# Moving row maxima ahead of scores, and shares of values by one exponential, in two attentions of a four-layer transformer

## What was changed

Within `a2` and `a3` no operation is added or taken out but one `warm` (a matmul whose result is not read). In both, the second half's `max_scores` 5, 6 and 7 go earlier, so that 6 stands ahead of the first `scores` of that half; VectorE takes all eight maxima ahead of the first half's `take_heads`; `scores` 7 goes ahead of the third `weigh`; and ScalarE copies the first values behind exponential 5 in place of 6. In `a3` the second half's first `max_scores` also go one place ahead of the first half's `scores` 4 to 7, ScalarE's second `stack` goes behind exponential 5, and the second half's first `take_heads` goes ahead of the router's `share`.

```diff
@@ TensorE, third attention
+        a2.max_scores(pe, 1, 5)
         a2.turn_max(pe, 1, 0)
         a2.warm(pe, 1, 1)
-        a2.max_scores(pe, 1, 5)
+        a2.max_scores(pe, 1, 6)
         a2.scores(pe, 1, 0)
         a2.scores(pe, 1, 1)
-        a2.max_scores(pe, 1, 6)
+        a2.max_scores(pe, 1, 7)
         a2.scores(pe, 1, 2)
         a2.turn_heads(pe, 0, 1)
-        a2.max_scores(pe, 1, 7)
         a2.scores(pe, 1, 3)
...
         a2.scores(pe, 1, 6)
+        a2.scores(pe, 1, 7)
         a2.weigh(pe, 1, 2)
-        a2.scores(pe, 1, 7)
         a2.turn_heads(pe, 1, 0)
@@ TensorE, fourth attention
+        a3.max_scores(pe, 1, 0)
         a3.scores(pe, 0, 4)
+        a3.max_scores(pe, 1, 1)
         a3.scores(pe, 0, 5)
-        a3.max_scores(pe, 1, 0)
+        a3.max_scores(pe, 1, 2)
         a3.weigh(pe, 0, 1)
         a3.scores(pe, 0, 6)
-        a3.max_scores(pe, 1, 1)
+        a3.max_scores(pe, 1, 3)
+        a3.scores(pe, 0, 7)
         a3.weigh(pe, 0, 2)
-        a3.scores(pe, 0, 7)
-        a3.max_scores(pe, 1, 2)
+        a3.max_scores(pe, 1, 4)
         a3.turn_heads(pe, 0, 0)
         a3.weigh(pe, 0, 3)
-        a3.max_scores(pe, 1, 3)
+        a3.max_scores(pe, 1, 5)
+        a3.turn_max(pe, 1, 0)
         a3.warm(pe, 1, 1)
-        a3.max_scores(pe, 1, 4)
-        a3.warm(pe, 1, 1)
-        a3.turn_max(pe, 1, 0)
-        a3.max_scores(pe, 1, 5)
+        a3.max_scores(pe, 1, 6)
         a3.scores(pe, 1, 0)
         a3.scores(pe, 1, 1)
-        a3.max_scores(pe, 1, 6)
+        a3.max_scores(pe, 1, 7)
         a3.scores(pe, 1, 2)
         a3.turn_heads(pe, 0, 1)
-        a3.max_scores(pe, 1, 7)
         a3.scores(pe, 1, 3)
...
         a3.scores(pe, 1, 6)
-        a3.weigh(pe, 1, 2)
         f3.turn(pe, 0)
         a3.scores(pe, 1, 7)
+        a3.weigh(pe, 1, 2)
         f3.score(pe, 0)
@@ ScalarE (the same for a2 and a3)
         a3.exponent(act, 1, 5)
+        a3.take_values(act, 1, 0)
         a3.exponent(act, 1, 6)
-        a3.take_values(act, 1, 0)
@@ ScalarE, fourth attention alone
         a3.exponent(act, 0, 4)
+        a3.exponent(act, 0, 5)
         a3.stack(act, 1, 1)
-        a3.exponent(act, 0, 5)
@@ VectorE (the same for a2 and a3)
         a3.head_max(dve, 1, 5)
-        a3.take_heads(chain, dve, 0, 0)
         a3.head_max(dve, 1, 6)
         a3.head_max(dve, 1, 7)
+        a3.take_heads(chain, dve, 0, 0)
         a3.take_heads(chain, dve, 0, 1)
@@ VectorE, fourth attention alone
         f3.rank(chain, dve, 0)
+        a3.take_heads(chain, dve, 1, 0)
         f3.share(chain, dve, 0)
         for e in range(f3.E):
-            if e in (0, 1):
-                a3.take_heads(chain, dve, 1, e)
+            if e == 1:
+                a3.take_heads(chain, dve, 1, 1)
```

More of the change, by code:

```diff
@@ L2867, in _ @@
         a2.exponent(act, 1, 5)
+        a2.take_values(act, 1, 0)
         a2.exponent(act, 1, 6)
-        a2.take_values(act, 1, 0)
         a2.exponent(act, 1, 7)
@@ L3015, in _ @@
         a2.head_max(dve, 1, 5)
-        a2.take_heads(chain, dve, 0, 0)
         a2.head_max(dve, 1, 6)
         a2.head_max(dve, 1, 7)
+        a2.take_heads(chain, dve, 0, 0)
         a2.take_heads(chain, dve, 0, 1)
```

## The program it belongs to

```python
scores = jnp.einsum('bnhd,bmhd->bhnm', q, k) / jnp.sqrt(jnp.float32(HEAD_DIM))   # third; 16 heads of 8
scores = jnp.where(pad, scores, -jnp.inf)
scores = jnp.where(causal, scores, -jnp.inf)
attn = jax.nn.softmax(scores, axis=-1)
out = jnp.einsum('bhnm,bmhd->bnhd', attn, v).reshape(b, s, d)
...
x = x + _L2_xattn_ref(_layernorm(x, axis=-1), ctx_1024, ctx_1024, mask_BxS2_if1, ...)
x = x + _L2_ffn_ref(_layernorm(x, axis=-1), ...)          # ternary weights
x = x + _L3_xattn_ref(_layernorm(x, axis=-1), ctx_1024, mask_BxS2_ik0, ...)
x = x + _L3_ffn_ref(_layernorm(x, axis=-1), ...)          # 16 experts, the best 4 of each row
```

## Baseline

| what | value |
|---|---|
| measured time, median of 3 | 419.23 us (419.02 to 422.24) |
| the profiled execution's own time | 420.08 us |
| span of its slowest core, and of all eight | 418.4 us; 410.7 to 418.4 us |
| mean granted TensorE clock of that core | 0.984 of full speed |
| busy: PE, PEld, DVE, ACT, POOL | 88%, 65%, 60%, 62%, 36% of the span |
| the fourth attention's first scores by key, second half | at 342.45 us |
| the experts' first steady matmuls after it | from about 356 us |

### Profiler output for the unedited kernel

The page is one execution under the profiler, slowest core; times in us unless marked ns, Lnnn a source line. Parts: engine busy times, 40 slices in busy tenths (PEclk is TensorE's granted clock), DMA queues, the critical chain, the costliest instruction groups (busy, mean ns, idle before and its releaser), DMA issues. The chain is left out here.

```text
span 418.4 us, 9285 instructions; the slowest of 8 cores (410.7 to 418.4 us)
## 1 busy us (share of the span) xinstructions
PE 370.1 (88%) x3301; PEld 270.9 (65%) x3301; DVE 249.9 (60%) x789; ACT 260.6 (62%) x604; POOL 149.1 (36%) x318
## 2 busy tenths in 40 slices
PE   4598999999998987899997998989878978999996
PEld 1365656665664643478895655988555545999995
DVE  5976777777777732349575673777556755342121
ACT  5167888887886884676864457324452355775753
POOL 7455383483352110539975541250122101000000
PEclk9599999999999999999999999999999999999999
DMA  6614556556446400550201598120400000000000
GB/s 175 129 42 115 148 159 153 136 161 165 123 141 179 174 2 1 164 229 2 75 2 31 107 289 345 40 75 16 188 2 0 2 1 3 0 2 7 4 0 9
DMA packets 39782, 37.61 MB, mean 90 GB/s; under 512 B 3717, under 2 KB 36664, under 8 KB 38712
## 3 DMA queue, kind: packets, MB, share of 16 engines
q1 hardware_dynamic: 39736, 37.01, 30.5%
HBM read 29.78 MB, written 7.21 MB: 88 GB/s over the span
## 5 line engine op out<-in xcount | busy, mean ns | idle before, releaser
L701 DVE TENSOR_REDUCE a_nmax<-bank 128x2 f32<-128x512 f32 x128 | 82.5, 687 | 28.7 <-PE bank L417 27.9
L636 ACT ACTIVATE a_probs<-bank 128x512 f32<-128x512 f32 x128 | 70.2, 607 | 13.7 <-PE bank L440 13.0
L417 PE MATMUL bank<-ks,qs 96*128 96x256 bf16 x256 | 49.5, 274 | 4.6 <-DMA ks<-a_k_dram 3.8
L2273 PE MATMUL bank<-xnT,expert_weights 128*128 128x128 f32 x384 | 50.9, 277 | 0.0
L440 PE MATMUL bank<-qs,ks 128*128 128x256 bf16 x256 | 48.8, 274 | 2.2 <-ACT qs L604 2.2
L2273 PEld LDWEIGHTS bank<-xnT,expert_weights 128*128 128x128 f32 x384 | 46.5, 192 | 0.7 <-issue 0.4
L1863 DVE TENSOR_REDUCE h_nmax<-bank 128x2 f32<-128x512 f32 (+1 forms) x48 | 30.0, 643 | 16.6 <-PE bank L1848 13.0
L458 PE MATMUL bank<-a_probs,vaug 128*32 128x256 f32 x512 | 34.3, 385 | 2.5 <-ACT a_probs L636 2.5
L1944 ACT ACTIVATE own_probs<-bank 128x512 f32<-128x512 f32 (+1 forms) x48 | 26.2, 561 | 14.6 <-PE bank L1933 14.3
L440 PEld LDWEIGHTS bank<-qs,ks 128*128 128x128 bf16 x256 | 20.9, 97 | 18.0 <-issue 7.3
L1296 PE MATMUL bank<-xnT,expert_weights 128*128 128x256 f32 x132 | 31.0, 384 | 0.6 <-ACT xnT L223 0.3
(11 more groups left out here) (338 smaller groups left out, 763.2 us busy)
## 6 DMA issues: line engine op xcount, KB each, us to landing
expert_weights<-in_f_weights SPq DMA_DIRECT2D x8, 1024.0 KB, 11.6
expert_weights<-in_f_weights SPq DMA_DIRECT2D x8, 792.0 KB, 6.5
ks<-a_k_dram SPq DMA_DIRECT2D x32, 96.0 KB, 4.1
expert_weights<-in_f_weights SPq DMA_DIRECT2D x4, 768.0 KB, 10.2
qs<-a_q_dram SPq DMA_DIRECT2D x14, 192.0 KB, 4.0
a_k_dram<-a_parts SPq DMA_DIRECT2D x8, 192.0 KB, 2.0
a_q_dram<-a_parts SPq DMA_DIRECT2D x7, 192.0 KB, 2.1
ks<-a_k_dram SPq DMA_DIRECT2D x6, 192.0 KB, 3.2
```

The lines of the kernel that those rows point to most:

```text
L417: i = pe.matmul(bank[:, t * S:(t + 1) * S], q[:, t * P:(t + 1) * P], k, start=True, stop=True)
L636: act.activation(probs[:, h % (2 * QUARTER), :], c.psum[SCB[(H * b + h) % len(SCB)]][:, :], ACT.Exp, scale=SCALE).then_inc(exp_done, 1)
L701: dve.tensor_reduce(nmax[:, h // 8, :, h % 8], c.psum[MAXB[h % 2]][:, :].rearrange("p (t k) -> p t k", t=2), AXX, ALU.max, negate=True).th ...
L2273: i = pe.matmul(bank[:, b * P:(b + 1) * P], self.w[:, e, b, :], h.xnT, start=True, stop=True)
```

## A guess before measuring

In the fourth attention the row maxima set the pace, and after the change the copy of the first half's last values would bind. With nothing from the third attention, 419.2 minus 3.2 gave 416.0 us, range 413.8 to 418.9.

## Timing with the edit

The edit saved 0.66% of the run time.

The changed kernel takes 417.5 us (median; 414.42 to 419.24) beside 420.12 us for the kernel before in the same series: a ratio of 0.9934, 95% interval 0.9914 to 0.9955, so about 2.8 us or 0.7% faster. Ratios, and means over several executions, leave out the slow ones (one die over 1% longer at a lower clock, or a time over 1.5% above the kernel's fastest), and the medians do not, so a ratio is not the quotient of two medians.

A forecast was written before the change was run, and what follows sets the result against it.

The forecast's parts named there:

- Maxima about 1.0 us sooner, scores 1.8 us sooner, bound by the copy of the first half's last values.: Fourth attention, second half: reductions start about 1.0 us sooner, scores near 340.6, 1.8 us sooner, bound by the values' copy.
- The head transpose pays about 0.6 us for a division placed behind all eight maxima.: Fourth attention, TensorE: the head transpose waits for a later division, taking about 0.6 us off the last two maxima's gain.
- A denser queue wins back 0.5 to 1 us of the clock.: Fourth attention: granted clock averaged 0.72 between 342 and 348; a denser queue wins back another 0.5 to 1 us.
- Values one exponential sooner, less a router score behind one more share, leave 3.2 us.: Fourth attention to experts' start: earlier values, less a router score behind one more share (0.64 us), leave about 3.2 us.
- In the third attention I expect nothing; earlier maxima and later divisions about cancel.: Third attention: last share of values about 1 us sooner, but the ternary transpose follows another chain, so no gain.
- The counter-case: Both attentions: delayed head transposes block TensorE, the clock falls elsewhere, time 420 us; chance of slower by over 1%: 0.06.

## Looking back

### Why the prediction was mostly right, and where it missed

The main cause: in the fourth attention the second half's row maxima came too late for its scores, because TensorE made their inputs behind the first half's scores and shares of values. With the inputs put ahead, the second half's scores start 2.08 us sooner (6.79 in place of 8.87 us from the transpose of the first half's late maxima), and with these edits alone the stage takes 19.48 us in place of 21.67 at the full clock. The values copied one exponential sooner, with the last scores ahead of a share of values and one division ahead of the router's work, bring it to 18.80. The fourth attention's edits alone gave a ratio of 0.9914 to the kernel before (0.9883 to 0.9946), the third attention's alone 1.0 (0.9969 to 1.0031). In the mean span of the eight cores over the executions of one series, the fourth attention's edits took off 3.1 us, the earlier maxima alone 2.2, and the third attention's edits nothing that stands out of the noise.

The forecast of 416.0 us lies 1.5 us below the measured 417.5. Of that, 0.9 us is the starting point (419.2 us, where the series with the change gave 420.12); the gain itself was forecast at 3.2 us and measured at 2.8.

Point by point:

- "Maxima about 1.0 us sooner, scores 1.8 us sooner, bound by the copy of the first half's last values." Right in the times, not shown in the bound. The first reduction started 1.29 us behind the stage's start and not 2.31 (335.12 less 333.83; 335.90 less 333.59 before), and the scores came 2.08 us sooner. The copy of values, forecast between 339.5 and 339.9 on a core whose stage began 0.24 us earlier, ran from 339.44 to 339.82. But TensorE's transpose of the maxima ended at 339.85, so the copy is not shown to be what held the scores back: TensorE's own order ends as late. The second scores came 11.39 us into the stage, forecast 11.5 (345.1 less 333.59).
- "The head transpose pays about 0.6 us for a division placed behind all eight maxima." Right: TensorE waited 0.60 us there. With that wait in it, the time from first to second scores shrank only from 4.71 to 4.60 us at the full clock; the later part of the reordered maxima brought next to nothing.
- "A denser queue wins back 0.5 to 1 us of the clock." The direction is right, the size holds for the core from which it was forecast and not for the mean. Before, the granted clock fell in this stage on four of eight cores, which took 22.14 to 23.25 us in place of 21.67, and the slowest core, from which the forecast was read, lost 0.74 us (22.41 less 21.67). Averaged over the eight cores it was 0.41 us. With all of the fourth attention's edits it fell there on none of 24 core records (eight cores in each of three kernels: the whole change, the fourth attention's edits alone, and the whole change with TensorE's wait in the third attention filled). Without the values copied sooner it fell on 10 of 24 (the kernel before, the third attention's edits alone, and the earlier maxima alone).
- "Values one exponential sooner, less a router score behind one more share, leave 3.2 us." The stage gained 2.87 us at the full clock and 3.28 us in the mean of the eight cores (22.08 to 18.80), so this was nearly right.
- "In the third attention I expect nothing; earlier maxima and later divisions about cancel." This step failed, though not by much. The transpose with which the ternary layer begins came 0.13 us later (15.78 in place of 15.65 us from the second half's first scores for maxima). The shares of values, which end 1.53 us sooner and were given no effect since the transpose hangs on another chain, opened a wait of 1.79 us on TensorE. Behind it the granted clock fell on five of eight cores (to 0.50, from 313.50 to 315.50 us on one of them), and the stretch that follows took 19.4 to 19.7 us in place of 18.7: 0.57 us in the mean of the eight cores. So by the profiled execution the sum loses 0.70 us: 3.28 less 0.70 is 2.58 us, beside a measured 2.8 (1.9 to 3.6 by the interval). That the kernel's time carries this cost is not shown: over the executions of a series the third attention's edits alone lengthened the mean span of the eight cores by 0.25 us, with a standard error of 0.27.
- The counter-case, "the delayed head transposes block TensorE, it idles, the clock falls in other stretches", came true in part, but by another door. TensorE waited for the delayed divisions, 0.71 us in the third attention and 0.60 us in the fourth, and the clock was full behind both. What let it fall was work that ended early ahead of an event that did not move.

That the wait of 1.79 us lets the clock fall is shown by filling it: with six matmuls whose result is not read, TensorE's wait was 0.39 us, the 0.71 us for the division ahead of it stayed, and the clock was full on all eight cores. In the profiled executions it fell behind this transpose on 7 of 16 core records with the wait of 1.8 us and on none of 32 without it. Whether the third attention's edits or the filling move the measured time is not settled: the ratios of the whole change (0.9934), of the fourth attention's edits alone (0.9914) and of the filled wait (0.9899) have overlapping intervals. The Trainium skill, in TensorE: Matmul & The Clock Gate, section "What's actually happening", says that "the default state is throttled, and activity releases the throttle"; these traces agree on the cores where the clock fell, with a granted clock of 1.00 before the wait and 0.65 in the 4 us behind it on one core of the whole change, and of 1.00 and 0.58 on one with the third attention's edits alone. On the other nine of the 16 core records the same wait left it at 1.00.

### What to carry to other kernels

When an engine works in program order, look at which chain ends last before its next step and move that chain's inputs ahead of work that has slack; the gain is that chain's lead up to the next bound. Here the scores came 2.08 us sooner and then stood behind a copy of values and a transpose that ended within 0.03 us of each other. Work that ends sooner ahead of an event that does not move gains nothing, and on TensorE the idle time it leaves can cost the clock of the stage behind it. Compare stages by marks within each core: the cores of one execution reached the same stage 4 to 11 us apart, while the stages repeat to a few hundredths of a microsecond as long as the clock is full.

### What was not expected of the hardware

- Behind the same wait of 1.8 us the clock falls on some cores and not on others: on five of eight with the whole change, on two of eight with the third attention's edits alone. What decides it is open.
- The time from the last sum of `x` to the end of a core's span, in which the output is stored, has two levels, 3.5 to 3.6 us and 4.4 to 4.9 us. After the change seven of eight cores had the longer one in the profiled execution, one of eight before, two with the fourth attention's edits alone, none with the third's alone, one with the earlier maxima alone and none with the wait filled. It lies behind the last computing instruction; whether the change has a part in it is not settled, and it makes the spans of that one execution look about 0.9 us worse than the stages.
